# Joining 22 expert slots of 128 rows into 11 wide ones, with the weights copied within SBUF

### What is the reference?

```python
h = signature_tokens(x, W, b)              # 64 sequences x 63 steps, 128 features
h = h + attention(layernorm(h), ...)
# the mixture of experts, E = 8, top 1, D = 128, I = 512; 4,032 tokens
xf = layernorm(h).reshape(-1, 128)
wts, idx = top_k(xf @ gate_w.T, 1);  wts = softmax(wts)       # one expert: the weight is 1
g = silu(einsum('nd,eid->nei', xf, w1)) * einsum('nd,eid->nei', xf, w3)
y = einsum('nei,edi->nd', g * comb[:, :, None], w2)           # comb: one-hot of idx
y = y + gelu(xf @ sw1.T) @ sw2.T                              # shared expert
out = h + y.reshape(x.shape)
```

### What does the change do?

Slots 9 to 30 become 11 items of two slots of one expert (`ITEMS`); slots 0 to 8 and 31 to 38 stay single. In a wide item 128 weight columns are stationary and 256 row columns move, so that the gated product comes out turned already, in `GW`, and `g_turn` and `g_turned` are left out for it. [...] `down(k-1)` follows `up(k)` for wide items. The table of the late slots is made in two parts: pairs first (turns 2 to 5), then the rest (turns 5 and 6), with new helper functions for its arithmetic that are cut here.

```diff
+WIDE = 11
+ITEMS = [(n,) for n in range(EARLY)] + [(n, n + 1) for n in range(EARLY, EARLY + 2 * WIDE, 2)] + [(n,) for n in range(EARLY + 2 * WIDE, SLOTS)]
+NI = len(ITEMS)
+NARROW = [item[0] for item in ITEMS if len(item) == 1]
+LAST_ROW = (FILL * FILLS - 1) * 128
...
+def done_at(k):
+
+    narrow = [i for i in (k - 2,) if len(ITEMS[i]) == 1]
+    return narrow + [i for i in (k - 1,) if i < NI and len(ITEMS[i]) == 2]
...
-    Xh, Xl = (wide[:, 2 * F * n:2 * F * n + 2 * F].rearrange("p (u f) -> p u f", u=2) for n in range(2))
+    Xh, Xl = (wide[:, 4 * F * n:4 * F * n + 4 * F].rearrange("p (u f) -> p u f", u=2) for n in range(2))
+
+
+    GW = [x.rearrange("p (c s) -> p c s", c=IC) for x in (flat[:, 6 * I:8 * I], LS[:])]
+    wb_in = [sem("wb_in0"), sem("wb_in1")]
...
-    psX, psT = PS[6][:, 0:128], PS[5][:, :].rearrange("p (i s) -> p i s", i=IC)
+    psX, psT = PS[6][:, 0:256], PS[5][:, :].rearrange("p (i s) -> p i s", i=IC)
...
-            for k in range(SLOTS):
-                if k == EARLY:
+            for i in range(NI):
+                if i == EARLY:
                     sp.wait_ge(table_ready, 3)
+                    for b in (EARLY, EARLY + 1):
+                        Sync.weights_in(sp, b)
                     for n in range(RS):
-                        sp.wait_ge(scattered[n], 32 * len(range(n, NG, RS)))
-                if k >= XB:
-                    n = k - XB
-                    sp.wait_ge(stored[n % 2], 16 * (n // 2 + 1))
-                r = sp.value_load(RO[0:1, k:k + 1], min_val=0, max_val=(FILL * FILLS - 1) * 128)
-                sp.dma_start(XS[:, k % XB], routed[bass.ds(r, 128), :]).then_inc(xs_in[k % XB], 16)
+                        sp.wait_ge(scattered[n], 32 * len(range(n, NB // GB, RS)))
+                if i == EARLY + WIDE:
+                    sp.wait_ge(table_ready, 4)
+                for n in ITEMS[i]:
+                    if n >= XB:
+                        sp.wait_ge(stored[n % 2], 16 * ((n - XB) // 2 + 1))
+                    r = sp.value_load(RO[0:1, n:n + 1], min_val=0, max_val=LAST_ROW)
+                    sp.dma_start(XS[:, n % XB], routed[bass.ds(r, 128), :]).then_inc(xs_in[n % XB], 16)
+                if EARLY <= i - 1 and i + 1 < EARLY + WIDE:
+                    Sync.weights_in(sp, i + 1)
+
+        def weights_in(sp, i):
+
+            n = ITEMS[i][0]
+            if i - 2 >= EARLY:
+                sp.wait_ge(up_done, 2 * (ITEMS[i - 2][-1] + 1))
+            e = sp.value_load(OF[0:1, n:n + 1], min_val=0, max_val=E - 1)
+            for q, w in enumerate((W1h, W1l)):
+                sp.dma_start(WB[:, i % 2, q].bitcast(f32), w[:, bass.ds(e, 1)].rearrange("p e i -> p (e i)").bitcast(f32)).then_inc(wb_in[i % 2], 16)
...
+        def x_high(act, i):
+
+            w = 128 * len(ITEMS[i])
+            act.wait_ge(xt_done, i + 1)
+            if i >= 2:
+                act.wait_ge(up_done, 2 * (ITEMS[i - 2][-1] + 1))
...
+        def silu(act, i):
+            for n in ITEMS[i]:
+                act.wait_ge(up_done, 2 * n + 1)
+                wait_from_one(act, gx_ready, n - 1)
+                act.activation(SG[:, n % 2], psU[n % 2][0], ACT.Silu).then_inc(sg_ready, 1)
...
-        def gate(dve, n):
-            dve.wait_ge(up_done, 2 * n + 2)
-            dve.wait_ge(sg_ready, n + 1)
-            wait_from_one(dve, gt_done, n - 1)
-            dve.tensor_tensor(GX[:, n % 2], psU[n % 2][1], SG[:, n % 2], ALU.mult).then_inc(gx_ready, 1)
...
+        def gate(dve, i):
+
+            for half, n in enumerate(ITEMS[i]):
+                dve.wait_ge(up_done, 2 * n + 2)
+                dve.wait_ge(sg_ready, n + 1)
+                if len(ITEMS[i]) == 1:
+                    wait_from_one(dve, gt_done, NARROW.index(n) - 1)
+                    to = GX[:, n % 2]
+                else:
+                    if half == 0 and i - 2 >= EARLY:
+                        dve.wait_ge(y_done, ITEMS[i - 2][-1] + 1)
+                    to = GW[i % 2][:, 2 * half:2 * half + 2].rearrange("p c s -> p (c s)")
+                dve.tensor_tensor(to, psU[n % 2][1], SG[:, n % 2], ALU.mult).then_inc(gx_ready, 1)
...
+        def x_turn(pe, i):
+
+            for t, n in enumerate(ITEMS[i]):
+                pe.wait_ge(xs_in[n % XB], 16 * (n // XB + 1))
+                if t == 0:
+                    wait_from_one(pe, xl_ready, i)
+                ins = pe.transpose(psX[:, 128 * t:128 * t + 128], XS[:, n % XB, 0:F], ident)
+            ins.then_inc(xt_done, 1)
+
+        def up(pe, i):
+
+            first = ITEMS[i][0]
+            if first in (0, EARLY, EARLY + 2 * WIDE):
+                pe.wait_ge(table_ready, {0: 1, EARLY: 3}.get(first, 4))
+            e = Tensor.expert[i] = pe.value_load(OF[0:1, first:first + 1], min_val=0, max_val=E - 1)
+            pe.wait_ge(xl_ready, i + 1)
+            if len(ITEMS[i]) == 2:
+                pe.wait_ge(wb_in[i % 2], 32 * len(range(EARLY + (i - EARLY) % 2, i + 1, 2)))
+            for half, n in enumerate(ITEMS[i]):
+                wait_from_one(pe, gx_ready, n - 1)
+                for h in range(2):
+                    if len(ITEMS[i]) == 1:
+                        for p, (a, b) in enumerate(((Xh, W1h), (Xh, W1l), (Xl, W1h))):
+                            ins = pe.matmul(psU[n % 2][h], a[:, i % 2, 0:128], b[:, bass.ds(e, 1), I * h:I * h + I].rearrange("p e i -> p (e i)"),
+                                            start=(p == 0), stop=(p == 2))
+                    else:
+                        for c in range(2):
+                            lo = I * h + 128 * (2 * half + c)
+                            for p, (a, q) in enumerate(((Xh, 0), (Xh, 1), (Xl, 0))):
+                                ins = pe.matmul(psU[n % 2][h][:, 256 * c:256 * c + 256], WB[:, i % 2, q, lo:lo + 128],
+                                                a[:, i % 2], start=(p == 0), stop=(p == 2))
+                    ins.then_inc(up_done, 1)
...
+        def down(pe, i):
+
+            if len(ITEMS[i]) == 1:
+                pe.wait_ge(gf_ready, NARROW.index(ITEMS[i][0]) + 1)
+            else:
+                pe.wait_ge(gx_ready, ITEMS[i][-1] + 1)
+            for t, n in enumerate(ITEMS[i]):
+                wait_from_one(pe, os_ready, n - 1)
+                if n == 0:
+                    pe.wait_ge(w2_in, 16 * E)
+                    pe.wait_ge(table_ready, 2)
+                if n == 1:
+                    pe.wait_ge(bs_ready, NB // GB)
+                for c in range(IC):
+                    rows = GT[:, NARROW.index(n) % 2, c] if len(ITEMS[i]) == 1 else GW[i % 2][:, c, 128 * t:128 * t + 128]
+                    ins = pe.matmul(psY[n % 2], rows, W2[:, bass.ds(Tensor.expert[i], 1), c].rearrange("p e f -> p (e f)"),
+                                    start=(c == 0), stop=(c == IC - 1))
+                ins.then_inc(y_done, 1)
...
-        flat, n_k = sb("KV", [128, 4096 + 6 * G8 * SP], f32r), G8 * SP
+        flat, n_k = sb("KV", [128, 3072], f32r), G8 * SP
+        WB = sb("WB", [128, 2, 2, 2 * I], f32r)
...
-        VC = flat[:, 4096:4096 + G8 * 6 * SP].rearrange("p (g c s) -> p g c s", g=G8, c=6)
+        VC = WB[:].rearrange("p u q i -> p (u q i)")[:, 0:G8 * 6 * SP].rearrange("p (g c s) -> p g c s", g=G8, c=6)
...
-            for k in range(1, SLOTS + 1):
-                if on(k + 1, 0, SLOTS):
+            for k in range(1, NI + 1):
+                if on(k + 1, 0, NI):
                     on_act.x_high(act, k + 1)
-                if on(k, 0, SLOTS):
+                if on(k, 0, NI):
                     on_act.silu(act, k)
-                on_act.g_turned(act, k - 1)
+                if len(ITEMS[k - 1]) == 1:
+                    on_act.g_turned(act, k - 1)
...
-            for k in range(2, SLOTS + 2):
-                if on(k + 1, 0, SLOTS):
+            for k in range(2, NI + 2):
+                if on(k + 1, 0, NI):
                     on_dve.x_low(dve, k + 1)
-                if on(k, 0, SLOTS):
+                if on(k, 0, NI):
                     on_dve.gate(dve, k)
-                on_dve.result(dve, k - 2)
+                for i in done_at(k):
+                    on_dve.result(dve, i)
                 if k == 2:
                     dve.wait_ge(table_ready, 2)
-                    tiles(used)
+                    tiles_left()
                 if k == 3:
-                    table(EARLY, SLOTS, True)
+                    pairs_taken()
+                    late_rows()
                 if k == 4:
-                    table(EARLY, SLOTS, False)
+                    late_experts(EARLY, EARLY + 2 * WIDE)
+                if k == 5:
+                    late_table(EARLY, EARLY + 2 * WIDE)
+                    rest_taken()
+                if k == 6:
+                    late_rows()
+                    late_experts(EARLY + 2 * WIDE, SLOTS)
+                    late_table(EARLY + 2 * WIDE, SLOTS)
...
-            for k in range(2, SLOTS + 2):
-                if on(k + 1, 0, SLOTS):
+            for k in range(2, NI + 2):
```

(129 more changed lines are left out.)

### Where does the old version spend its time?

One profiled execution on the slowest core, in us unless ns is written; L12 is line 12 of the kernel. 1 busy time (PEld: TensorE's weight loads), 2 busy tenths in 40 slices (PEclk: granted clock), 3 DMA queues, 4 the chain that ended last, 5 costly groups with the idle time before them and its releaser, 6 DMA issues. The chain is left out here.

```text
span 617.4 us, 14493 instructions
## 1 busy us (share of the span) xinstructions
PE 574.9 (93%) x4386; PEld 473.0 (77%) x4386; DVE 458.5 (74%) x1248; ACT 253.9 (41%) x626; POOL 252.8 (41%) x266
## 2 busy tenths in 40 slices
PE   2698999999999999999999999999999799999993
PEld 0476888888888888888666777878787688888882
DVE  6969889999999998787675878887788564444441
ACT  3422333333333332232033564655556555555551
POOL 3923325544555443331013346454653343333332
PEclk9788999999999999999999999999999999999998
DMA  8401466655666644455555734333321323222210
GB/s 290 54 1 50 136 200 208 197 182 175 183 200 208 192 148 141 152 169 174 181 123 132 169 82 122 102 95 95 85 55 36 85 72 85 74 62 78 62 33 1
DMA packets 108752, 75.43 MB, mean 122 GB/s; under 512 B 48112, under 2 KB 103063, under 8 KB 108704
## 3 DMA queue, kind: packets, MB, share of 16 engines
q1 hardware_dynamic: 103212, 68.00, 38.7%
q0 software_dynamic: 3296, 6.27, 3.2%
q10 hardware_dynamic: 2196, 0.53, 0.5%
HBM read 25.99 MB, written 49.33 MB: 122 GB/s over the span
## 5 line engine op out<-in xcount | busy, mean ns | idle before, releaser
L1235 DVE SCALAR_TENSOR_TENSOR P<-PSC,QN 128x1024 f32<-128x1024 f32 x64 | 75.2, 1217 | 13.4 <-PE PSC L1405 13.4
L551 DVE SCALAR_TENSOR_TENSOR Z<-PSC,Vt,Z 126x128 f32<-126x128 f32 x224 | 78.6, 351 | 8.4 <-PE PSC L679 0.6
L679 PE MATMUL PSC<-Wh,Ah 128*126 128x512 f32 x256 | 79.2, 432 | 0.0
L679 PE MATMUL PSC<-Wl,Ah 128*126 128x512 f32 x256 | 71.7, 402 | 2.7 <-DVE Wl L515 2.7
L339 POOL TENSOR_TENSOR INCl<-INC,INCh 126x512 fp32r<-126x512 f32 x31 | 40.1, 1293 | 78.5 <-ACT INCh L415 78.5
L679 PE MATMUL PSC<-Wh,Al 128*126 128x512 f32 x256 | 70.7, 398 | 0.0
L791 POOL DMA_INDIRECT out_h<-LC,KVH x39 | 38.0, 974 | 70.5 <-DVE LC L830 70.0
L679 PEld LDWEIGHTS PSC<-Wl,Ah 128*126 128x126 f32 x256 | 48.6, 190 | 15.2 <-issue 3.1
L848 PE MATMUL PSC<-W1h,IM 128*128 x156 | 58.7, 416 | 1.0 <-issue 0.9
L679 PEld LDWEIGHTS PSC<-Wh,Al 128*126 128x126 f32 x256 | 48.6, 190 | 12.3
L455 ACT ACTIVATE XT<-PS 128x126 f32<-128x126 f32 x32 | 8.9, 278 | 107.4 <-PE PS L727 107.4
(11 more groups left out here) (224 smaller groups left out, 1332.1 us busy)
## 6 DMA issues: line engine op xcount, KB each, us to landing
routed<-nobody SPq DMA_DIRECT2D x30, 1170.0 KB, 5.2
KVH<-routed SPq DMA_DIRECT2D x39, 130.0 KB, 2.2
IM<-v_pad SPq DMA_DIRECT2D x124, 36.0 KB
WRW<-in_w SPq DMA_DIRECT2D x16, 256.0 KB, 3.1
R<-h_rows SPq DMA_DIRECT2D x16, 129.9 KB
W1l<-in_wsig SPq DMA_DIRECT2D x4, 512.0 KB, 8.2
W<-in_w SPq DMA_DIRECT2D x8, 256.0 KB
q_raw<-QS SPq DMA_DIRECT2D x32, 63.0 KB
```

The lines of the kernel that those rows point to most:

```text
L551: ins = dve.scalar_tensor_tensor(Z[:, u], psU[h][:, d], sc, Z[:, u], ALU.mult, ALU.add)
L679: ins = pe.matmul(out, a, w, start=(n == 0), stop=(n == len(turn) - 1))
L1235: dve.scalar_tensor_tensor(P[:, b], psC[u], 0.0, QN[:, g % 2, b:b + 1].broadcast_to([128, DK, SP]), ALU.max, ALU.mult).then_inc(p_ready, 1)
```

### How long did it take before?

| | |
|---|---|
| median of 3 runs | 615.45 us (614.43 to 617.75) |
| profiled execution, span | 617.4 us |
| TensorE busy | 574.9 us, 93% |
| VectorE / ScalarE / GpSimd busy | 458.5 / 253.9 / 252.8 us |
| row load of a slot (130 KB), issue to landing | 2.2 us, median of 39 |
| a slot's scatter to the output, issue to landing | 2.4 us, median of 39 |

### What happened to the run time?

New time over old: 1.117, so slower.

The kernel with the change takes 688.0 us (median of 5 runs, 686.4 to 689.13), against 615.45 us before: a ratio of 1.117 (95% interval 1.1137 to 1.1196), 73 us slower. The profiled execution spans 686.7 us.

A forecast was written before the change was run, and what follows sets the result against it. The prediction took the kernel to be bound by TensorE alone where the change acts, and added 31 us for nine loops through SyncE and 4 for the start and longer table: 615.5 + 31 + 4 = 650 us, range 634 to 677.

The forecast's parts named there:

- The full TensorE before, and what the wide form gives it: In the 39-slot stage TensorE alone binds; a pair falls from 5.68 to about 4.8 us, some 9 us over 11 pairs.
- The count of loops: In the wide part, nine items pay for the loop through SyncE, 31 us in all.
- The length of a loop: Per wide item, weights and rows, then turn, then up products: about 9.1 us, 3.4 more than the pair before.
- the falling clock: In the wide items, gaps make the granted clock fall, up takes twice as long and the time comes near 675 us.
- The transfer: In SyncE's queue, 1,024 KB of weights plus 260 KB of rows per item take about 6 us with the issues.
- The turn of x: On TensorE, the turn of an item's rows before its up products takes 0.2 us.
- The start: At the first two wide items, 2 MB of weights go ahead of the rows behind a later table: about 3 us.
- The longer table: On VectorE, the longer table chains cost about 1 us.
- Copies that pass the rows by: In the queue, rows pass the weights or the transfer hides; TensorE stays full at 4.8 us a pair: 607 us; faster 0.07.

### Why was the prediction right in direction and too low in size?

The prediction was 650 us, with a range of 634 to 677; the change takes 688.0. It said that the wide items would run in a loop through SyncE, because the rows of the next item are issued behind the copies of its weights, which wait for the products of the item before. That is the main cause of the measured slowdown: with the rows of each item issued ahead of the copies of its weights and nothing else altered, the kernel took 622.7 us, 65 of the 73 us less (about 4 of them at the start of the wide part, the rest in the loop).

- **The full TensorE before, and what the wide form gives it.** The prediction took 4.8 us for a pair in the wide form against 5.68 before. Right: with rows ahead and no copies after the second wide item, the chain shows 4.86 us, and the kernel took 611.8 us, 3.2 us less by the medians than the kernel before in the same comparison (ratio 0.9935, interval 0.9891 to 0.998). The forecast for that case was 9 us less. Its first wide items are still apart by 5.7 to 6.9 us (518.21, 524.19, 529.93, 536.81), in part in waits for rows (1.08 us before one turn of x); the others keep the pace of 4.86.
- **The count of loops.** Nine loops were forecast. Right: from the first wide item to the tenth it is 115.8 us in the timeline (523.52 to 639.30), against nine pairs of 5.68, which are 51.1; 64.7 us more. The eleventh came without a wait for rows.
- **The length of a loop: the step that failed.** The prediction put it at about 9.1 us: 6 for the transfer, 0.2 for the turn, 2.8 for the products. It is 12.9 in the mean, so the nine loops are 33.9 us longer than forecast. The products are the larger part: 44.9 us in the nine loops, 19.7 more than nine times 2.8. They take 4.4 to 5.46 us in nine of the eleven wide items and 3.1 in the first and the last, because the granted clock is 0.50 at their start, 1.2 GHz and not 2.4; before each of the nine TensorE had waited 3.4 to 5.3 us for rows. The prediction named the falling clock, with 675 us, but as the less likely case; its likeliest case held the full clock through gaps of more than 4 us. That the clock falls with the gaps was shown by filling them with idle matmuls: six of nine items came back to 3.1 us, and the time fell to 675.9. The other 14.2 us lie between the products, 7.9 us a loop against the 6.3 left by the forecast, so even the 675 of the half clock would have been 13 too low. The Trainium skill (TensorE: Matmul & The Clock Gate, "HAM oscillation — how this bites in real kernels") describes a loop whose wait for a DMA makes every pass start throttled; by that rule the products of each of these items would start at 1.2 GHz, and the trace agrees: even in the two shortest (4.38 and 4.97 us) the granted clock is 0.50 over the first 2 us.
- **The transfer: nearly the right size for a wrong reason.** It is 7.0 us from the end of the products to the turn of the second rows, where 6 were forecast by the bytes (1,284 KB through one queue, scaled from other transfers, with the issues counted in). But 4.67 us of it is SyncE issuing two copies and a row load and reading the next row number, one after the other, and 2.27 the landing of the last rows, which is about what such a load takes alone (2.2 before). The copies keep the 16 DMA engines 0.96 busy in the middle of the wait, but mostly beside SyncE's work. With the copies cut from 512 KB to 16 KB and every issue left in, the loop was still 11.9 us and the kernel took 677.0 us; bytes that set the length would have brought it to about 650. The Trainium skill (DMA: Bandwidth & Descriptors, "Issuing engines are not separate DMA queues") calls the sequencer's time to initiate a DMA "usually small relative to the DMA itself". Here that holds for the issue of a copy (0.5 us against 2.9 or 3.7 to landing) but not for a row load, whose row number is read and worked out first: about 1.6 and 1.4 us of SyncE's time (581.67 to 584.8 for both) against 2.27 to landing. For these loads the measurement decides.
- **The turn of x.** 0.2 us was taken; from the turn of the second rows to the start of the products it is 0.76 (0.34 for the turn and 0.41 after it).
- **The start.** About 3 us of wait was forecast for the first rows, behind 2 MB of copies and a table one turn later. The eighth slot's products and the ninth's are 8.63 us apart (510.65 to 519.28) instead of 2.84: 5.8 us more, and the ninth slot itself takes another 1.4 at the lower clock. The longer table was put at 1 us; from the first slot's products to the eighth's it is 23.0 us against 22.6 before, so 0.4. Together the start cost 7.6 us where 4 were forecast.
- **Copies that pass the rows by.** The way to a faster kernel, 607 us, supposed that the rows pass the copies or that the copies are hidden. Even where they are issued ahead, the copies cost 10.9 us (622.7 against 611.8), since SyncE still has them in front of the rows of a later item; how these 10.9 us divide between SyncE's time, the slower scatters and the bytes was not separated.

So of the 73 us the order of the issues made 65.3 and copies that run ahead 10.9, against 3.2 gained by what is left, the wide form with its start. The three add up because each run is compared with the next; the sum is no check of its own.

### What carries over to other kernels?

Where one queue issues both what a consumer wants next and what may come later, look at what each issue waits for: a prefetch that is held by a buffer's release, put ahead of an input, turns the prefetch into a loop through the consumer. Count the issuing engine's own time in such a loop and not only the bytes: here it took 4.67 us from the end of the products to the second of two row loads, whose addresses are read at run time, behind two copies. And when a change makes gaps of several microseconds (3.4 to 5.3 here) in a TensorE that was full, price its products at the half clock in the likeliest case.

### What did the runs show that was not expected?

- SyncE's read of a row number from SBUF takes 0.83 and 0.65 us while the copies of 512 KB run; with copies of 16 KB each takes 0.27.
- Two copies of 512 KB within SBUF, issued 0.6 us apart, land 2.9 and 3.7 us after their issue (medians): 1,024 KB in about 4.3 us. Of the two row loads behind them, the one issued in their midst had its rows in after some 3.0 us (582.96 to the turn at 585.94); the one issued as they ended (584.46) landed in 2.27 us.
- Sixteen idle matmuls in a wait of some 4 us held the full clock in six of nine items; why the other three dropped (4.4 to 4.6 us for the products) is open.
